# Zeros of the value buffer written by ScalarE instead of GpSimd

## The diff under test

The two memsets leave GpSimd. ScalarE writes the same zeros as 0.0 times a broadcast column of ones, in two ACTIVATE instructions of 120x1836 elements, after its last DMA issue and before its first task; it waits for `ones` first.

```diff
@@ block.gpsimd
             eng.tensor_scalar(gs[:, :], g1, 1.0 / (PC * 128), None, ALU.mult).then_inc(gs_ready, 1)
-            for half in (v3a, v3b):
-                eng.memset(half[:, :, :, :], 0.0).then_inc(zeroed, 1)
 
             counts = {"mv": 0, "km": 0}
@@ block.scalar
             act.dma_start(liveB[:, DIM:], i["in_live"][0, DIM:].partition_broadcast(128)).then_inc(l_live, 16)
             by_token(5)
+            act.wait_ge(consts, 1)
+            for half in (v3a, v3b):
+                eng.activation(half[:, :, :, :].rearrange("p a j n -> p (a j n)"), ones[0:KROWS, 0:1].to_broadcast([KROWS, half_images * 3 * 6 * VW]), ACT.Copy, scale=0.0).then_inc(zeroed, 1)
```

## The computation

```python
h = _L0_tok_ref(x, ...)          # 16x16 patches, LayerNorm, x @ W + bias, LayerNorm, + positions
h = jnp.concatenate([cls_tok broadcast, h], axis=1)
h = h + _L0_attn_ref(_layernorm(h), w_attn, w_proj)       # 16 heads of 16, causal, quantised weights
h = h + _L0_ffn_ref(_layernorm(h), weight, aux1, aux2, bias)
h = h + _L1_attn_ref(_layernorm(h), ...)                  # 16 heads of 16, masked heads
h = h + _L1_ffn_ref(_layernorm(h), ...)                   # 16 experts, top 1, capacity, 256 -> 1024 -> 256
```

## Where the time went without the edit

| | |
|---|---|
| time, median of 3 runs | 345.68 us (345.63 to 347.43) |
| profiled execution, its own time | 347.61 us |
| its span | 345.5 us |
| PE busy | 325.3 us (94%) |
| DVE busy | 196.3 us (57%) |
| ACT busy | 168.5 us (49%) |
| POOL busy | 135.4 us (39%) |
| chain that ended last | PE 81%, DVE 7%, ACT 4%, POOL 4% |
| mean granted TensorE clock | 0.972 of full speed |

### Its profile

One profiled execution on the slowest core, in us unless ns is written; L12 is line 12 of the kernel. 1 busy time (PEld: TensorE's weight loads), 2 busy tenths in 40 slices (PEclk: granted clock), 3 DMA queues, 4 the chain that ended last, 5 costly groups with the idle time before them and its releaser, 6 DMA issues.

```text
span 345.5 us, 8877 instructions
## 1 busy us (share of the span) xinstructions
PE 325.3 (94%) x3254; PEld 237.2 (69%) x3254; DVE 196.3 (57%) x525; ACT 168.5 (49%) x483; POOL 135.4 (39%) x247
## 2 busy tenths in 40 slices
PE   4797999999999999999999999979999999999993
PEld 3575877787888778888788888766455464364461
DVE  4616899764476866685946888850342361361350
ACT  0534983475465666557675566531342441450440
POOL 4117687734344666455645453650003012012012
PEclk9779999999999999999999999969999999999998
DMA  7999900000000035224401024968999998983300
GB/s 229 417 390 415 409 4 8 25 25 13 24 25 12 25 99 170 61 100 128 142 21 54 21 72 148 376 210 276 387 388 387 352 388 318 346 328 127 125 11 13
DMA packets 38234, 61.05 MB, mean 177 GB/s; under 512 B 10591, under 2 KB 29000, under 8 KB 37840
## 3 DMA queue, kind: packets, MB, share of 16 engines
q1 hardware_dynamic: 33912, 51.14, 42.2%
q10 hardware_dynamic: 2632, 7.10, 5.4%
q0 software_dynamic: 1648, 2.24, 1.9%
HBM read 54.21 MB, written 8.48 MB: 181 GB/s over the span
## 4 chain that ended last, share of the span: by engine, by line
PE 81%; DVE 7%; ACT 4%; POOL 4%; issue 2%; DMA 1%; DVEq 0%; POOLq 0%
PE bank L1108 13%; PE bank L1075 12%; PE bank L961 9%; PE bank L1014 6%; PE bank L1030 5%; PE bank L1001 5%; PE bank L991 5%; PE bank L972 5%; PE bank L1086 4%; PE bank L1037 3%; PE bank L1114 3%; PE bank L946 2%; PE bank L1020 2%; PE bank L903 2%; PE bank L937 1%
## 5 line engine op out<-in xcount | busy, mean ns | idle before, releaser
L862 POOL DMA_INDIRECT out<-mid,idx x12 | 11.7, 977 | 98.0 <-DVE mid L1487 98.0
L843 POOL TENSOR_TENSOR mid<-mid,tab 128x608 f32<-128x608 f32 x32 | 38.5, 1209 | 25.8 <-PE bank L991 14.1
L1108 PE MATMUL bank<-early,mid 128*64 128x256 f32 (+1 forms) x448 | 43.7, 381 | 0.0
L1391 DVE TENSOR_REDUCE mx<-bank 102x16 f32<-102x608 f32 x32 | 25.1, 784 | 30.1 <-PE bank L991 29.9
L1268 ACT ACTIVATE mid<-bank,cols 128x64 f32<-128x64 f32 (+1 forms) x128 | 25.9, 333 | 25.1 <-PE bank L1086 25.1
L1075 PE MATMUL bank<-early,mid 128*64 128x512 f32 (+1 forms) x192 | 36.2, 596 | 0.7 <-ACT mid L1251 0.7
L1108 PEld LDWEIGHTS bank<-early,mid 128*64 128x64 f32 (+1 forms) x448 | 25.3, 123 | 15.8 <-issue 2.9
L961 PE MATMUL bank<-xnT,attn 128*128 128x256 f32 (+1 forms) x160 | 34.9, 371 | 0.7 <-DVE attn L1346 0.7
L961 PEld LDWEIGHTS bank<-xnT,attn 128*128 128x128 f32 x160 | 29.0, 190 | 4.4 <-issue 1.3
L827 POOL TENSOR_SCALAR rs<-mv 128x1 f32<-128x1 f32 (+2 forms) x50 | 12.8, 255 | 47.9 <-DVE mv L1306 46.2
L828 POOL TENSOR_TENSOR rs<-rs,mhalf 128x1 f32<-128x1 f32 (+2 forms) x50 | 29.5, 589 | 4.2
(11 more groups left out here) (154 smaller groups left out, 636.2 us busy)
## 6 DMA issues: line engine op xcount, KB each, us to landing
early<-in_w SPq DMA_DIRECT2D x52, 512.0 KB, 8.1
expert_in<-k_empty SPq DMA_DIRECT2D x6, 514.0 KB, 24.6
early<-in_xf SPq DMA_DIRECT2D x4, 768.0 KB, 16.7
early<-in_xt ACTq DMA_DIRECT2D x4, 768.0 KB, 23.3
xnT<-in_w SPq DMA_DIRECT2D x4, 512.0 KB, 8.0
tokens<-in_w SPq DMA_DIRECT2D x4, 512.0 KB, 8.6
attn<-in_w SPq DMA_DIRECT2D x4, 512.0 KB, 8.6
mid<-expert_in SPq DMA_DIRECT2D x6, 257.0 KB, 6.3
```

The lines of the kernel that those rows point to most:

```text
L843: eng.tensor_tensor(km[:, n % 2], bc(kT[:, :, n * PCOLS:(n + 1) * PCOLS], 2, 4), bc(bc(quarterm[:, :], 2, PCOLS), 1, KC), ALU.mult).then_i ...
L1108: ins = mm(Yp[m % 2][a * width:(a + 1) * width, 0:DIM], hT[:, m % 2, c, a * width:(a + 1) * width], w2s[e % W2_SLOTS][:, c, :], start=c == ...
L1391: link(eng.tensor_reduce(mxv, sv, AX.X, ALU.max))
```

## A guess before measuring

The chain ran through VectorE's weighing, column sums, tables and first tile, then from about 60 us almost throughout TensorE. 345.7 - 2.0 = 343.7 us, and a small part of the clock's return made it 343.4 us, range 341.2 to 345.5.

## Timing with the edit

New time over old: 0.9862, so faster.

| | before | changed |
|---|---|---|
| median of 5 runs | 345.83 us | 342.43 us |
| lowest to highest | 345.63 to 347.43 us | 340.43 to 343.02 us |
| profiled execution, its own time | 347.61 us | 340.43 us |
| its span | 345.5 us | 338.5 us |
| mean granted clock | 0.972 | 0.982 |

The ratio is 0.9862, 95% interval 0.983 to 0.9895: 4.8 us faster by the ratio (345.83 x 0.0138), 3.4 us by the two medians. The profiled pair lies 7.2 us apart, because the profiled execution of before is one of its longer ones and that of the changed kernel its shortest. So the traces show where the time goes, but the size must be taken from the ratio. The ratio on record is itself a larger gain than the five times of each kernel give by their medians (0.9902) or their means (0.9880), and its interval doesn't hold the medians' value.

What follows compares the result with a forecast made beforehand.

Steps and rivals of the forecast that it cites:

- VectorE's first multiply was held off by the memsets: Embedding weight's weighing on VectorE: first multiply falls from 3.24 to about 0.5 us, sixth step ends near 8.5, not 11.5 us.
- the column sums and all behind them come 2.0 us earlier: TensorE, idle 2.02 us before the column sums: these, the tables and all tiles start about 2.0 us earlier; most reaches the end.
- the zeros on ScalarE are free: Two added ACTIVATEs, about 1.75 us each, 3.5 us the pair; first statistics slip from 11.76 to about 13.8 us, costing nothing.
- the clock gives back "up to 2 us more": Half clock around 15 to 20 us, behind the idle stretch: up to 2 us back if it recovers sooner; small part taken.
- The rival that earlier stores and loads hold up the patch loads: SyncE's stores and weight loads start 2 us earlier, delay ScalarE's patch loads, statistics hold up tiles: 347.5 us; chance of slower 0.05.

## Afterwards

### Why the prediction was right in direction and wrong in size

The main cause of the gain: two GpSimd memsets (1.63 and 1.62 us) no longer hold VectorE's first multiply of the embedding weight, which falls from 3.24 to 0.35 us. That starts TensorE's column sums 2.1 us earlier and takes away the idle stretch of TensorE behind which a 10.2 us stretch at half clock (granted clock 0.50, 1.2 GHz) used to run over the position tables and the first tile. The kernel went from 345.83 to 342.43 us by the medians, 4.8 us by the ratio of 0.9862 (0.983 to 0.9895). Repeats in two later sets of runs gave ratios of 0.9833 and 0.9846. The forecast was 343.4 us, a gain of 2.3 us, with a range of 341.2 to 345.5 us. The measured median lies in the range, but by the ratio the gain is twice the forecast one.

- **That VectorE's first multiply was held off by the memsets: right.** It took 0.35 us without them (forecast about 0.5 us). With the two memsets put back on GpSimd, and ScalarE's zeros kept, the multiply took 3.24 us again and the kernel 347.32 us against 347.29 us for the kernel before in the same set of runs. With the multiply written in VectorE's scalar_tensor_tensor form beside the untouched memsets it took 0.48 us and the kernel 341.07 us. The Trainium skill, page "SBUF — State Buffer", section "Who interferes with whom", says that VectorE's copy and tensor_scalar operations in a two-port mode and GpSimd share a pair of ports that one instruction holds whole, while the other fully blocks. The traces agree for the 3.24 us; by that page an operation with two SBUF inputs contends only with GpSimd's reads, and the 0.48 us beside a memset, which reads nothing, agree too.
- **That the column sums and all behind them come 2.0 us earlier: right for the column sums, and in the traced pair to the end.** They went from 11.66 to 9.53 us, 2.13 us, and the traced pair's lead at the first tile, 7.18 us in all, was still 7.0 us at the end. With the gap filled by 7 useless matmuls, so that the column sums started at 12.15 us, the part of TensorE's timeline that lies about 41 us further on came 2.6 us later than in the changed kernel's first trace, just as much as the column sums did. But that part lay 2.0 us further back in another trace of the changed kernel, and the ratios (0.9879 with the gap filled, 0.9833 to 0.9862 for the changed kernel) put only 0.6 to 1.6 us between the two kernels. How much of the shift an average execution keeps is not shown.
- **That the zeros on ScalarE are free: right.** They took 1.73 and 1.72 us (forecast 1.75), and the first statistics slipped 0.8 us, less than the 2.0 us forecast; GpSimd waited 0.86 us for them, off the chain that ended last. Zeros written later on GpSimd gave 341.25 us, ratio 0.9856, the same gain with no work for ScalarE.
- **That the clock gives back "up to 2 us more", of which 0.3 us went into the sum: the step that failed.** The term was mis-sized twice. Its full size in the traced pair is 4.9 us: 3.05 us on the 14 passes of the tables (6.34 to 3.29 us) and 1.85 us on the first tile. The prediction went by half clock around 15 to 20 us; in the trace it lasted from 12.1 to 22.4 us. And the share of it that went into the sum was far too small. The kernel before with only its gap filled by 7 useless matmuls, its column sums 0.5 us later than without the filling, took 342.98 us, ratio 0.9879 (0.9853 to 0.9905), and its trace showed full clock over the tables and the first tile. So without any shift the clock was worth 4.2 us there (347.29 x 0.0121) plus the 0.5 us. In the measured ratio, 4.8 us less 2.1 us of shift leave 2.7 us for it. The two estimates, 4.7 and 2.7 us, don't agree, but either is far above 0.3 us.
- **The rival that earlier stores and loads hold up the patch loads: it didn't happen.** The stores began at 13.57 us instead of 15.82 us, and ScalarE's next tile started at 15.88 us instead of 16.30 us.

With the gap (1.6 to 2.0 us of idle TensorE), three traces of three had 10.2 us of half clock from 12.1 to 12.7 us on. Of eleven without it, or with at most 0.96 us of it, seven had none and four had 3.4 us before 24 us. Idle time is not the only cause: in two of these four TensorE had been busy throughout, once in the kernel before with its gap filled by 13 useless matmuls (half clock from 16.8 us) and once in the changed kernel with a filler that came only later (from 13.6 us).

What stays open: which stretches run slower in the executions that were not traced, so how the average gain splits between shift and clock is a subtraction, not a measurement. The kernel before took 345.3 to 345.9 us in a part of its executions, 4 of 12 in one set and 12 of 23 in another, and the mean clock bounds what those can hold. Near 345.4 us it gives 15.8 us of half clock in all ((1 - 0.977) x 2 x 343.4), where the first trace has 19.3 us. In all 14 traces 6.8 or 10.2 us of it stand between 217 and 235 us and 1.8 to 3.2 us at the end, so an estimate from these is that at most about 7 us are left for the front, against 10.2 us in both traces. For the changed kernel the mean clock doesn't tell: its four untraced executions of the first set (342.28 to 343.02 us) show 0.981 to 0.982 as the traced one (340.43 us) does. The trace with the later filler shows 0.982 too, with 3.4 us of half clock in the front, and took 342.10 us, so the same mean can hide such a stretch.

How long TensorE's first matmuls take varies from execution to execution as well. The same bias matmuls took 4.68 and 5.07 us in two traces of the kernel before, and 4.95 to 5.10 us in three of the changed one. The Trainium skill, page "TensorE: Matmul & The Clock Gate", section "What's actually happening", calls the warm-up at a kernel's start "run-variable"; the traces agree for these matmuls.

### What to carry to other kernels

Where a VectorE operation takes far longer than its neighbours of the same size, look at what GpSimd ran in just that stretch: here two memsets that nobody waited for cost the critical path 2.1 us, and moving them by 3 us on the same engine, or changing the form of the VectorE operation, won as much as giving them to another engine. An idle stretch of TensorE near the start is priced by more than its length: count also the matmuls behind it at both levels of the clock, all of them. Filling a gap with useless matmuls is a cheap test of that (342.98 us against 347.29 us), but as an optimisation fillers won nothing on top of the change that could be told apart (341.56 to 342.55 us against 342.22 us).

### What was not expected of the hardware

- The tensor_scalar waited for both memsets, not for the one that was under way: it began at 5.26 us and ended at 8.50 us, the memsets ran from 5.17 to 6.80 us and 6.74 to 8.36 us. So GpSimd's next instruction went first, as far as its spans, which are rough, can tell.
- A scalar_tensor_tensor over as many values, 128x256, is slower alone, 0.48 against 0.35 us, and far faster beside the memsets, 0.48 against 3.24 us.
- The bias matmuls took 4.5 to 5.5 us in the traces of all versions that start with them; 4.92 us of useless matmuls ahead of them made them 2.76 us. They ran at least in part at half clock, though the stretches before 10 us are shown at 1.00: there the granted clock as the profile shows it doesn't fit the durations. In these traces the first record of the clock stands only at 8.2 to 11.0 us, and the later it stands, the longer the bias matmuls took (4.52 us with 8.2 us, 5.46 us with 11.0 us).
- Half clock came from 13.6 us for 3.4 us in a trace in which TensorE had been busy since 4.79 us, and from 16.8 us in one in which it had been busy since 4.75 us.
